# Steady order of the scan's steps laid out anew on five queues, and the loop over groups written out

## The diff under test

The steady order of all five queues is another order of the same steps. With it the three `ps_r` banks are dealt out otherwise (`R_OF`), and the last row takes over the parts of TensorE's order that the banks require. The loop over groups is a Python loop, so that the steps of all 14 rows stand in the program one after the other, and register values in waits become constants. No step is added or dropped. The hunk of SyncE's queue and the one of the last row on TensorE are left out below; of the others the changed lines stand.

```diff
@@ -1504,11 +1504,11 @@
         R_OF = {
             "turn": (1, 0, 2, 1, 2, 0, 1, 0, 0, 2),
-            "cb": (1, 0, 1, 2),
-            "diag": (1, 2, 2, 0, 0, 1, 2, 1),
+            "cb": (1, 0, 0, 2),
+            "diag": (1, 2, 2, 1, 0, 1, 1, 1),
             "off": (0, 0, 2, 0, 0, 1, 0, 2),
             "st": (0, 1, 1, 2, 2, 0),
-            "ssq": (1, 0, 0, 2),
+            "ssq": (2, 0, 0, 2),
         }
         def upto(i, per, u, k):
@@ -1542,7 +1542,7 @@
             row(0, -1, 1)
-            with engine.Fori(0, MG - 1) as i:
+            for i in range(MG - 1):
                 row(i, 0, BATCH + 1)
                 row(i, 1, BATCH + 1)
             row(MG - 1, 0, BATCH)
@@ -1834,11 +1834,11 @@
-                    x_decayed(b, 1); decay_state(b, 1); add_off(b, 1); w_low(b, 17); w_low(b + 1, 0); w_low(b + 1, 1)
-                    x_decayed(b, 2); decay_state(b, 2); add_off(b, 2); add_squares(b, 0); inv_std(b, 0); add_off(b, 3)
-                    add_squares(b, 1); w_low(b + 1, 2); w_low(b + 1, 3); inv_std(b, 1); w_low(b + 1, 4)
-                    w_low(b + 1, 5); w_low(b + 1, 6); add_squares(b, 2); w_low(b + 1, 7); inv_std(b, 2)
-                    add_squares(b, 3); w_low(b + 1, 8); w_low(b + 1, 9); w_low(b + 1, 10); w_low(b + 1, 11)
+                    x_decayed(b, 1); decay_state(b, 1); add_off(b, 1); w_low(b, 17); w_low(b + 1, 0); x_decayed(b, 2)
+                    decay_state(b, 2); w_low(b + 1, 1); add_off(b, 2); add_squares(b, 0); inv_std(b, 0)
+                    add_squares(b, 1); w_low(b + 1, 2); w_low(b + 1, 3); inv_std(b, 1); add_off(b, 3); w_low(b + 1, 4)
+                    w_low(b + 1, 5); w_low(b + 1, 6); add_squares(b, 2); inv_std(b, 2); w_low(b + 1, 7)
+                    w_low(b + 1, 8); w_low(b + 1, 9); add_squares(b, 3); w_low(b + 1, 10); w_low(b + 1, 11)
@@ -2069,21 +2069,21 @@
-                    w_high(b, 12); wo_high(b, 0); silu(b, 9); x_times_d(b, 7); gated(b, 0); exps(b, 0); exps(b, 1)
-                    wo_high(b, 1); w_high(b, 13); exps(b, 2); w_high(b, 14); exps(b, 3); gated(b, 1); wo_high(b, 2)
-                    gated(b, 2); exps(b, 4); exps(b, 5); w_high(b, 15); exps(b, 6); exps(b, 7); w_high(b, 16)
-                    gated(b, 3); wo_high(b, 3); gated(b, 4); exps(b, 8); exps(b, 9); wo_high(b, 4); exps(b, 10)
-                    exps(b, 11); gated(b, 5); wo_high(b, 5); w_high(b, 17); w_high(b + 1, 0); gated(b, 6)
-                    wo_high(b, 6); w_high(b + 1, 1); gated(b, 7); exps(b, 12); wo_high(b, 7); exps(b, 13)
-                    yg_high(b, 0); square(b, 0); exps(b, 14); exps(b, 15); w_high(b + 1, 2); yg_high(b, 1)
-                    square(b, 1); w_high(b + 1, 3); tap(b + 1, 0); tap(b + 1, 1); silu(b + 1, 0); yg_high(b, 2)
-                    tap(b + 1, 2); w_high(b + 1, 4); silu(b + 1, 1); square(b, 2); take_b(b + 1); w_high(b + 1, 5)
-                    tap(b + 1, 3); w_high(b + 1, 6); silu(b + 1, 2); tap(b + 1, 4); silu(b + 1, 3)
-                    x_times_d(b + 1, 0); w_high(b + 1, 7); x_times_d(b + 1, 1); yg_high(b, 3); tap(b + 1, 5)
-                    silu(b + 1, 4); x_times_d(b + 1, 2); w_high(b + 1, 8); square(b, 3); tap(b + 1, 6); silu(b + 1, 5)
-                    w_high(b + 1, 9); x_times_d(b + 1, 3); silu(b + 1, 6); x_times_d(b + 1, 4); tap(b + 1, 7)
-                    w_high(b + 1, 10); tap(b + 1, 8); silu(b + 1, 7); x_times_d(b + 1, 5); w_high(b + 1, 11)
-                    tap(b + 1, 9); silu(b + 1, 8); x_times_d(b + 1, 6)
+                    w_high(b, 12); silu(b, 9); gated(b, 0); wo_high(b, 0); exps(b, 0); exps(b, 1); x_times_d(b, 7)
+                    wo_high(b, 1); exps(b, 2); w_high(b, 13); exps(b, 3); w_high(b, 14); gated(b, 1); gated(b, 2)
+                    wo_high(b, 2); exps(b, 4); w_high(b, 15); exps(b, 5); exps(b, 6); w_high(b, 16); wo_high(b, 3)
+                    exps(b, 7); gated(b, 3); gated(b, 4); exps(b, 8); wo_high(b, 4); exps(b, 9); exps(b, 10)
+                    exps(b, 11); gated(b, 5); wo_high(b, 5); w_high(b, 17); wo_high(b, 6); gated(b, 6)
+                    w_high(b + 1, 0); exps(b, 12); gated(b, 7); wo_high(b, 7); exps(b, 13); exps(b, 14)
+                    w_high(b + 1, 1); w_high(b + 1, 2); yg_high(b, 0); square(b, 0); w_high(b + 1, 3); exps(b, 15)
+                    yg_high(b, 1); square(b, 1); tap(b + 1, 0); silu(b + 1, 0); tap(b + 1, 1); yg_high(b, 2)
+                    silu(b + 1, 1); tap(b + 1, 2); w_high(b + 1, 4); square(b, 2); w_high(b + 1, 5); tap(b + 1, 3)
+                    silu(b + 1, 2); x_times_d(b + 1, 0); w_high(b + 1, 6); tap(b + 1, 4); silu(b + 1, 3)
+                    x_times_d(b + 1, 1); take_b(b + 1); w_high(b + 1, 7); yg_high(b, 3); tap(b + 1, 5); silu(b + 1, 4)
+                    w_high(b + 1, 8); x_times_d(b + 1, 2); square(b, 3); tap(b + 1, 6); w_high(b + 1, 9)
+                    silu(b + 1, 5); silu(b + 1, 6); x_times_d(b + 1, 3); x_times_d(b + 1, 4); w_high(b + 1, 10)
+                    tap(b + 1, 7); tap(b + 1, 8); silu(b + 1, 7); x_times_d(b + 1, 5); tap(b + 1, 9); silu(b + 1, 8)
+                    w_high(b + 1, 11); x_times_d(b + 1, 6)
@@ -2470,20 +2470,20 @@
-                    take_cb(b, 0); x_times_dt(b, 6); wo_low(b, 0); weigh(b, 0); x_times_dt(b, 7); weigh(b, 1)
-                    weigh(b, 2); weigh(b, 3); take_diag(b, 0); take_diag(b, 1); take_cb(b, 1); wo_low(b, 1)
-                    weigh(b, 4); take_state(b, 0); weigh(b, 5); wo_low(b, 2); weigh(b, 6); weigh(b, 7)
-                    take_state(b, 1); wo_low(b, 3); take_diag(b, 2); take_cb(b, 2); take_diag(b, 3); take_off(b, 2)
-                    weigh(b, 8); weigh(b, 9); wo_low(b, 4); take_off(b, 3); wo_low(b, 5); weigh(b, 10); weigh(b, 11)
-                    take_state(b, 2); take_diag(b, 4); take_state(b, 3); wo_low(b, 6); take_diag(b, 5); take_cb(b, 3)
-                    y_gated(b, 0); take_off(b, 4); weigh(b, 12); weigh(b, 13); take_off(b, 5); wo_low(b, 7)
-                    yg_low(b, 0); weigh(b, 14); take_state(b, 4); take_state(b, 5); y_gated(b, 1); weigh(b, 15)
-                    mean_sq(b, 0); take_diag(b, 6); take_off(b, 6); add_out(b, 0); yg_low(b, 1); take_diag(b, 7)
-                    take_off(b, 7); conv(b + 1, 0); y_gated(b, 2); mean_sq(b, 1); conv(b + 1, 1); add_out(b, 1)
-                    yg_low(b, 2); conv(b + 1, 2); conv(b + 1, 3); x_times_dt(b + 1, 0); conv(b + 1, 4); y_gated(b, 3)
-                    mean_sq(b, 2); x_times_dt(b + 1, 1); yg_low(b, 3); add_out(b, 2); conv(b + 1, 5)
-                    x_times_dt(b + 1, 2); conv(b + 1, 6); conv(b + 1, 7); x_times_dt(b + 1, 3); mean_sq(b, 3)
-                    x_times_dt(b + 1, 4); conv(b + 1, 8); x_times_dt(b + 1, 5); conv(b + 1, 9); add_out(b, 3)
+                    x_times_dt(b, 6); wo_low(b, 0); take_cb(b, 0); x_times_dt(b, 7); weigh(b, 0); weigh(b, 1)
+                    weigh(b, 2); wo_low(b, 1); weigh(b, 3); take_diag(b, 0); take_diag(b, 1); take_cb(b, 1)
+                    weigh(b, 4); weigh(b, 5); wo_low(b, 2); weigh(b, 6); take_state(b, 0); weigh(b, 7)
+                    take_state(b, 1); take_diag(b, 2); take_diag(b, 3); take_cb(b, 2); take_off(b, 2); wo_low(b, 3)
+                    weigh(b, 8); wo_low(b, 4); take_state(b, 2); take_off(b, 3); weigh(b, 9); take_diag(b, 4)
+                    take_state(b, 3); wo_low(b, 5); weigh(b, 10); wo_low(b, 6); weigh(b, 11); take_diag(b, 5)
+                    take_cb(b, 3); weigh(b, 12); take_off(b, 4); y_gated(b, 0); take_off(b, 5); wo_low(b, 7)
+                    weigh(b, 13); yg_low(b, 0); weigh(b, 14); y_gated(b, 1); take_state(b, 4); take_state(b, 5)
+                    weigh(b, 15); mean_sq(b, 0); take_diag(b, 6); yg_low(b, 1); take_diag(b, 7); y_gated(b, 2)
+                    add_out(b, 0); take_off(b, 6); conv(b + 1, 0); take_off(b, 7); mean_sq(b, 1); conv(b + 1, 1)
+                    add_out(b, 1); yg_low(b, 2); conv(b + 1, 2); conv(b + 1, 3); y_gated(b, 3); x_times_dt(b + 1, 0)
+                    mean_sq(b, 2); conv(b + 1, 4); x_times_dt(b + 1, 1); yg_low(b, 3); add_out(b, 2); conv(b + 1, 5)
+                    x_times_dt(b + 1, 2); conv(b + 1, 6); x_times_dt(b + 1, 3); conv(b + 1, 7); x_times_dt(b + 1, 4)
+                    conv(b + 1, 8); mean_sq(b, 3); x_times_dt(b + 1, 5); conv(b + 1, 9); add_out(b, 3)
@@ -2787,33 +2787,33 @@
-                    conv_took(b, 8); proj(b, 10, ps_a[0]); xdt_took(b, 5); turn(b, 8, ps_r[0])
-                    exp_took(b - 1, 14); logs(b, 0, ps_l[0]); conv_took(b, 9); proj(b, 11, ps_a[1])
-                    exp_took(b - 1, 15); logs(b, 1, ps_l[1]); xdt_took(b, 4); cb_product(b, 0, ps_r[1])
-                    ms_took(b - 1, 3); turn(b, 9, ps_r[2]); exp_took(b, 0); logs(b, 2, ps_l[0])
-                    exp_took(b, 1); logs(b, 3, ps_l[1]); gate_took(b, 0); proj(b, 12, ps_a[0])
-                    xdt_took(b, 6); cb_product(b, 1, ps_r[0]); cbm_took(b, 0); y_diag(b, 0, ps_r[1])
```

(61 more changed lines are left out.)

## The program it belongs to

```python
# 2 sequences of 512 tokens, chunks of 128 tokens, 8 groups of 16 heads of 64
proj = hidden_states @ in_proj_w.T
gate, xBC, dt = jnp.split(proj, [INTER, INTER + CONV_DIM], axis=-1)
xBC = silu(depthwise_conv(xBC, conv_w) + conv_b)
x, Bm, Cm = jnp.split(xBC, [INTER, INTER + NG * SS], axis=-1)
# in each chunk, cs = cumsum(dt * A)
Lmat = jnp.where(tri, jnp.exp(cs[..., :, None] - cs[..., None, :]), 0.0)
scores = jnp.einsum('bclhn,bcshn->bchls', Cc, Bc) * Lmat
Ydiag = jnp.einsum('bchls,bcshp->bclhp', scores, xdt)
states = jnp.einsum('bclhn,bchl,bclhp->bchpn', Bc, decay_states, xdt)
Yoff = jnp.einsum('bclhn,bchpn,bchl->bclhp', Cc, prev, jnp.exp(cs))
yg = (Ydiag + Yoff + x * D) * jax.nn.silu(gate)
out = (yg_g * jax.lax.rsqrt(jnp.mean(jnp.square(yg_g), -1, keepdims=True) + EPS)) * norm_w
return out @ out_proj_w.T
```

## Where the time went without the edit

| | |
|---|---|
| time, median of 3 runs | 2985.25 us (2980.17 to 2985.99) |
| the profiled execution: its own time, its span | 2982.12 us, 2980.3 us |
| TensorE matmul busy in the span | 2773.0 us (93%) |
| VectorE, ScalarE, GpSimd busy | 64%, 50%, 37% |
| mean granted TensorE clock | 0.975 |
| matmul busy from 1500 to 1700 us | 187.71 of 200 us |

### Profiler output for the unedited kernel

The page is one execution under the profiler, slowest core; times in us unless marked ns, Lnnn a source line. Parts: engine busy times, 40 slices in busy tenths (PEclk is TensorE's granted clock), DMA queues, the critical chain, the costliest instruction groups (busy, mean ns, idle before and its releaser), DMA issues.

```text
span 2980.3 us, 47405 instructions
## 1 busy us (share of the span) xinstructions
PE 2773.0 (93%) x14376; PEld 2183.7 (73%) x14440; DVE 1912.2 (64%) x3691; ACT 1484.0 (50%) x2471; POOL 1089.8 (37%) x907
## 2 busy tenths in 40 slices
PE   7999999999989979999999999999999999999997
PEld 5777777777768767777777777777777777777776
DVE  4655665556574447667666666666666666666686
ACT  2433443334344337456456456456456456456453
POOL 1111111111020014454454454454454454554553
PEclk9999999999999979999999999999999999999998
DMA  3100100101112124223223123122212212223221
GB/s 121 57 25 28 35 28 28 35 25 28 32 39 74 39 59 137 54 58 91 54 58 94 51 61 88 57 59 84 63 56 83 65 57 85 63 57 86 61 76 43
DMA packets 111784, 178.57 MB, mean 60 GB/s; under 512 B 25280, under 2 KB 37296, under 8 KB 111472
## 3 DMA queue, kind: packets, MB, share of 16 engines
q1 hardware_dynamic: 111584, 176.05, 20.4%
HBM read 164.72 MB, written 11.27 MB: 59 GB/s over the span
## 4 chain that ended last, share of the span: by engine, by line
PE 39%; issue 10%; DVE 6%; POOL 6%; ACT 1%; SPq 0%; DMA 0%; DVEq 0%; POOLq 0%; another core or an unknown queue 0%; ACTq 0%
PE scan_ps_a L87 6%; PE scan_ps_a L88 6%; PE scan_ps_a L89 6%; PE scan_ps_r L2589 4%; PE scan_ps_out L87 3%; PE scan_ps_out L88 3%; PE scan_ps_out L89 3%; PE scan_ps_r L2601 2%; PE scan_ps_r L2612 2%; PE scan_ps_l L2575 2%; DVE scan_cv L2180 1%; POOL scan_w_lo L1761 1%; POOL all_dt_lo L1761 1%; DVE scan_dec L2223 1%; POOL scan_y L1791 1%
## 5 line engine op out<-in xcount | busy, mean ns | idle before, releaser
L2180 DVE SCALAR_TENSOR_TENSOR scan_cv<-scan_ps_a,scan_conv,scan_cv 128x511 f32<-128x511 f32 (+2 forms) x480 | 358.8, 748 | 142.3 <-ACT scan_cv L1922 131.0
L1761 POOL TENSOR_TENSOR scan_w_lo<-scan_w_raw,scan_w_hi 128x512 fp32r<-128x512 f32 x192 | 262.8, 1369 | 419.2 <-ACT scan_w_hi L1893 419.2
L87 PE MATMUL scan_ps_a<-all_xnT_hi,scan_w_hi 128*128 128x512 f32 x768 | 317.8, 414 | 16.0 <-issue 13.7
L2223 DVE TENSOR_TENSOR scan_dec<-scan_dec,scan_cbm 128x512 f32<-128x512 f32 x256 | 284.6, 1143 | 32.0 <-ACT scan_dec L1970 32.0
L89 PE MATMUL scan_ps_a<-all_xnT_hi,scan_w_lo 128*128 128x512 f32 x768 | 300.5, 391 | 0.0
L88 PE MATMUL scan_ps_a<-all_xnT_lo,scan_w_hi 128*128 128x512 f32 x768 | 299.8, 390 | 0.0
L87 PE MATMUL scan_ps_out<-scan_wo_hi,scan_yg_hi 128*128 128x512 f32 x512 | 214.6, 419 | 63.6 <-DVE scan_yg_lo L2280 62.3
L659 ACT ACTIVATE attn_prob<-attn_prob,attn_row_min 128x128 f32<-128x128 f32 (+3 forms) x256 | 144.2, 563 | 257.5 <-DVE attn_row_min L806 254.3
L1922 ACT ACTIVATE scan_cv<-scan_ps_a,scan_conv 128x512 f32<-128x512 f32 x160 | 123.7, 773 | 192.1 <-PE scan_ps_a L89 192.0
L88 PE MATMUL scan_ps_out<-scan_wo_lo,scan_yg_hi 128*128 128x512 f32 x512 | 210.3, 411 | 0.0
L89 PE MATMUL scan_ps_out<-scan_wo_hi,scan_yg_lo 128*128 128x512 f32 x512 | 209.2, 409 | 0.0
(11 more groups left out here) (345 smaller groups left out, 7306.2 us busy)
## 6 DMA issues: line engine op xcount, KB each, us to landing
scan_w_raw<-in_m_w_in SPq DMA_DIRECT2D x288, 256.0 KB, 2.7
scan_ecs<-ecs_scratch SPq DMA_DIRECT2D x96, 256.0 KB, 3.9
scan_wo_raw<-in_m_w_out SPq DMA_DIRECT2D x64, 256.0 KB, 2.9
attn_wq_raw<-in_w_qk SPq DMA_DIRECT2D x40, 256.0 KB, 2.8
attn_wo_raw<-in_w_o SPq DMA_DIRECT2D x32, 256.0 KB, 2.8
middle_w_raw<-in_w_gate_up SPq DMA_DIRECT2D x24, 256.0 KB, 2.7
val_scratch<-attn_prob SPq DMA_DIRECT2D x16, 256.0 KB, 2.3
attn_val<-val_scratch SPq DMA_DIRECT2D x16, 256.0 KB, 2.6
```

The lines of the kernel that those rows point to most:

```text
L87: pe.matmul(out, l_hi, r_hi, start=start, stop=False)
L1761: pool.tensor_tensor(w_lo[n % RING][:, :, :], w_raw[n % RAW][:, :, :], f32(w_hi[n % RING][:, :, :]), ALU.subtract).then_inc(w_lo_done, 1)
L2180: ins = dve.scalar_tensor_tensor(out=cv[n % 2][:, k:SEQ], in0=bank[:, 0:SEQ - k], scalar=conv_sb[:, n, CONV_K - 1 - k:CONV_K - k], in1=cv[ ...
L2223: dve.tensor_tensor(part, part, cbm[:, :].rearrange("p (a n) -> p a n", a=1) .broadcast_to([P, 4, CHUNK]), ALU.mult).then_inc(m_done, 1)
```

## Timing with the edit

Faster: a run takes 3.0% less time than it did.

The changed kernel takes 2892.88 us (median of 4 runs, 2892.19 to 2898.36), the kernel before 2983.36 us (4 runs): 90.5 us less, a ratio of 0.970 with a 95% interval of 0.968 to 0.972. It is faster.

The account below looks back on a forecast made before the run. TensorE was taken to bound the scan. From 2985 us, 52 us for the wait and its lower clock and 12 us for the loop came off, 6 us of new waits went on: 2927 us; predicted 2925 us, range 2885 to 2965 us.

Parts of the forecast that it names:

- TensorE bounds the scan and only its waits can be won: From 1500 to 1700 us TensorE is busy 187.71 of 200 us; no matmul is taken away, so only its waits count.
- The wait for the low half: TensorE's wait before each row's first output projection, 3.8 us, filled with 3.8 us of ready work: up to 53 us.
- the lower clock behind it: About nine matmuls behind that wait start 0.43 us apart, not 0.23: 1.8 us a row, up to 25 us in 14 rows.
- Writing the loop out: Takes away TensorE's pause at the loop's turns, six of 2.3 us, 13.7 us; counted as 12 us.
- New waits: Cost of splitting the next row's first weight earlier, handing three banks round otherwise and perhaps instruction loading: 6 us together.

## Review

### Why the forecast was right in kind and short by 30 us

The kernel took 90.5 us less (2892.88 us); forecast were 58 to 60 us (2925 us, range 2885 to 2965 us). The main cause is TensorE's own order. A projection of the next row (2.75 us) and a diagonal product (1.0 us) now run while VectorE makes the low half of the first gated chunk, for which TensorE stood still 3.8 us per row; these waits fell from 56.8 to 18.5 us. With only this placement undone in the changed kernel the time goes back to 2975.12 us, 82.2 us up. With only the projection moved in the kernel before it falls by 33.2 us. So the placement is the largest part, but how much of the 90.5 us it is depends on what stands around it.

- **TensorE bounds the scan and only its waits can be won.** Right. Its busy time hardly moved (2773.0 to 2759.7 us), and every edit that paid took away a wait of TensorE.
- **The wait for the low half, up to 53 us, and the lower clock behind it, up to 25 us, two thirds of both taken, 52 us.** The mechanism was right, and in the changed kernel so was the size: 38 us of wait are gone, and 9.9 us of slow starts (43.9 to 34.0 us: what projection matmuls lose that start 0.33 to 0.6 us after the one before and not 0.23 us). Putting the projection alone ahead in the kernel before brought nearly the same fall of this wait but only 4.4 us of slow starts, and 5.6 us of new waits. What I hadn't seen is how uneven the waits are, 5.5 us in rows of the first sequence and 2.4 us in the others: the second kind went to nothing, the first kept 2.7 us.
- **Writing the loop out, 12 us.** Right: 11.8 us in the old order, with the six pauses of 2.0 to 2.6 us gone. In the new order the same edit is worth 22.5 us (2915.38 against 2892.88 us), which the forecast did not have.
- **New waits, 6 us.** Less came: 3.2 us before sums of squares. The 2.1 us before one diagonal product is the old wait of that row, met one product earlier.
- **The step that failed: the sum left a wait out.** The forecast's own rows had TensorE waiting 10.7 us before the transposes of the next row, 0.8 us in 14 rows, and the sum had no term for it. In the new order VectorE gates the fourth chunk two steps earlier, in time in which it was idle. ScalarE's silu of the next row, which stood behind that chunk's high half, comes in time. This one step moved in the kernel before took the wait away and gave 14.5 us.
- **The lower clock was priced row by row, the same behind every wait.** It doesn't add up that way. In the kernel before slow starts stood behind all 15 waits for the low half, of 2.4 us as of 5.5 us, and behind none of the six pauses at the loop's turns; with the projection moved they stood behind all six pauses, of 2.1 to 2.3 us. A first-sequence wait cut from 5.5 to 2.7 us is still followed by them in the changed kernel, every time. Writing the loop out, moving the projection and gating earlier took 4.1, 4.4 and -0.3 us off the slow starts one by one and 18.7 us together (10.5 us more than the sum), and gave 59.5 us one by one and 71.0 us together (11.5 us more). That the 10.5 us are the cause of the 11.5 us is read from the traces, not shown by a run of its own; why one pause is followed by slow starts and another, as long, is not stays open.

The last 18.4 us, between these three edits and the changed kernel, lie in the remaining new order and were not isolated. The gain is then 11.8 + 33.2 + 14.5 + 11.5 + 18.4 = 89 us (the kernel before ran 1.1 us faster beside two of these runs). The forecast had the first two, at 64 us where alone they measured 45 us, less 6 us for new waits. So there is luck in the time falling inside the range, 8 us from its lower end: parts that the sum had too high and parts that it did not have at all partly made up for each other.

### What to carry to other kernels

Give each wait of the bounding engine a term in the sum, the short ones that recur in every row too: 0.8 us in 14 rows was worth 14.5 us. Work moved into a wait pays what the wait is long in that row, so look at the waits by kind of row and not at their mean. Waits of the same engine can be worth more removed together than one by one (71.0 against 59.5 us here). Look behind each wait at how far apart the next matmuls start, and look again after each edit: here, with one kind of wait gone, the slow starts stood behind another. And undoing one step in the new kernel (82.2 us) and doing it alone in the old one (33.2 us) are two different prices of it; run both before calling either its share.

### What the runs showed of the hardware

**A turn of the loop costs TensorE 2.0 to 2.6 us.** Between the seven turns the trace of the kernel before has six pauses of that length, for which the profile shows no releaser, and with the loop written out they are gone. The Trainium skill, "Advanced Engine Details and Errata", section Control Flow Timing, gives about 51 ns for an unconditional branch and about 108 ns for a compare with a branch; the pause measured here is some twenty times the larger, so a branch alone doesn't make it. What it is (loading of code, or the registers behind the waits) no run here separates. The written-out code shows no such pause, and its instruction queues moved 1.52 + 0.53 MB against 1.75 + 0.76 MB with the loop.

**Behind a wait of TensorE the lower clock can begin late.** Behind the wait of 5.47 us before 1875.88 us in the kernel before, the granted clock was 0.60 in the wait's last 3.48 us, 0.50 in the 4.00 us of work behind it and 0.99 in the next 4.12 us. Behind the wait of 2.68 us before 1412.49 us in the changed kernel it was 1.00 in the wait and in the first 1.41 us of work and 0.53 in the next 3.60 us. So nearly all of the lower clock fell on work there, and halving the wait did not save it.

**VectorE stands behind GpSimd, and that is most of what is left of the wait.** The low half takes 1.23 us in the median of its 64 times (the row below has least, median and longest in ns). It takes 3.36 us in seven rows of the first sequence, where GpSimd's add of the off-diagonal part starts 0.51 us before it; in seven rows of the second sequence it takes 2.29 us, but TensorE doesn't wait for it there:

```profile
L2280 DVE TENSOR_TENSOR scan_yg_lo<-scan_y,scan_yg_hi x64: 1207/1226/3364, 1195.7 to 2837.5; 128x1024 fp32r<-128x1024 f32 x64
```

In the changed kernel that add runs from 1408.51 to 1411.30 us, and the low half, begun at 1409.02, ends 1.08 us after it, at 1412.38 us: as if it had waited for GpSimd to end. It is so in all seven rows, and in eight rows of the kernel before within 0.02 us (there, for one, the low half ends at 1875.64 us, 1.08 us after GpSimd's add from 1871.78 for 2.78 us). Of the 2.68 us that TensorE still waits in these rows, 3.36 - 1.21 = 2.15 us are this, by my estimate. By the Trainium skill, "SBUF — State Buffer", section "SBUF: two separate sides", a VectorE operation with two inputs in SBUF and a GpSimd operation that reads SBUF need the same pair of ports, and whichever starts first holds it for its whole instruction. The trace agrees: GpSimd started 0.51 us ahead and VectorE ended 1.08 us after it. That keeping the two apart would win the rest of the wait was not tried.
